# Finding 18 columns of node rows instead of 14 on TensorE, from two float32r parts

**Profiler page.** The page is one execution under the profiler, slowest core; times in us unless marked ns, Lnnn a source line. Parts: engine busy times, 40 slices in busy tenths (PEclk is TensorE's granted clock), DMA queues, the critical chain, the costliest instruction groups (busy, mean ns, idle before and its releaser), DMA issues.

```text
span 7914.0 us, 77431 instructions
## 1 busy us (share of the span) xinstructions
PE 5415.2 (68%) x27115; PEld 2803.9 (35%) x27148; DVE 5484.0 (69%) x8259; ACT 2058.4 (26%) x3765; POOL 5700.7 (72%) x6014
## 2 busy tenths in 40 slices
PE   0009999999999999976756555655555555555553
PEld 0005555555555555543322222222222222222223
DVE  8437766776677667765557777777777777777772
ACT  0000100110011001115633344333334333333441
POOL 5777777777777777745357777777777777777776
PEclk9999999999999999988877666666666666666665
DMA  4412222222222222228965555555555555555552
GB/s 106 115 45 52 50 58 48 48 52 56 48 48 56 51 48 48 58 56 338 396 213 165 165 165 169 166 163 165 164 165 165 167 168 164 165 163 164 165 168 61
DMA packets 392057, 995.10 MB, mean 126 GB/s; under 512 B 171574, under 2 KB 220003, under 8 KB 371060
## 3 DMA queue, kind: packets, MB, share of 16 engines
q0 software_dynamic: 244128, 525.43, 28.3%
q1 hardware_dynamic: 147539, 464.72, 15.9%
HBM read 593.27 MB, written 395.35 MB: 125 GB/s over the span
## 4 chain that ended last, share of the span: by engine, by line
PE 30%; DVE 28%; POOL 22%; DMA 10%; issue 9%; ACT 1%; DVEq 0%; POOLq 0%; SPq 0%; ACTq 0%
PE ps L1008 28%; POOL arena L708 20%; DVE arena L1560 9%; DMA arena<-layer_rows,edge_row_index 6%; DMA layer_rows<-arena 3%; DVE arena L1522 2%; DVE aggregate_nodes L1520 2%; DVE arena L1555 2%; DVE arena L1351 2%; DVE h_nodes L1359 2%; DVE arena L1335 2%; DVE ps L1327 1%; DVE h_nodes L1554 1%; POOL dst_score_at_starts L744 1%; DVE arena L1362 1%
## 5 line engine op out<-in xcount | busy, mean ns | idle before, releaser
L708 POOL DMA_INDIRECT arena<-layer_rows,edge_row_index x5508 | 5218.1, 947 | 1768.0 <-issue 1717.4
L1008 PE MATMUL ps<-arena 128*128 128x396 bf16 (+1 forms) x10752 | 2736.6, 336 | 0.0
L1008 PE MATMUL ps<-h_nodes,arena 128*128 128x396 bf16 (+1 forms) x5376 | 1806.4, 336 | 0.0
L1095 PE MATMUL ps<-arena,weights_and_zeros 128*128 128x384 bf16 (+1 forms) x2144 | 818.3, 382 | 1195.5 <-ACT aggregate_nodes L929 1195.5
L1008 PEld LDWEIGHTS ps<-arena 128*128 128x128 bf16 x10752 | 1044.1, 98 | 784.7 <-issue 18.8
L1359 DVE TENSOR_TENSOR h_nodes<-ps,h_nodes 128x429 f32<-128x429 f32 x672 | 604.9, 900 | 808.7 <-PE ps L1008 808.7
L1560 DVE COPY_PREDICATED arena<-ps,arena 128x3072 f32<-128x3072 uint32 (+2 forms) x405 | 904.1, 2232 | 29.3 <-DVE arena L1522 1.8
L1095 PE MATMUL ps<-h_nodes,weights_and_zeros 128*128 128x384 bf16 (+1 forms) x2144 | 815.5, 380 | 0.0
L1095 PE MATMUL ps<-weights_and_zeros 128*128 128x384 bf16 (+1 forms) x2144 | 808.5, 377 | 0.0
L1095 PEld LDWEIGHTS ps<-arena,weights_and_zeros 128*128 128x128 bf16 x2144 | 237.1, 111 | 1429.9 <-ACT aggregate_nodes L929 1230.9
L1008 PEld LDWEIGHTS ps<-h_nodes,arena 128*128 128x128 bf16 x5376 | 523.8, 97 | 405.5 <-issue 9.1
(11 more groups left out here) (283 smaller groups left out, 6621.1 us busy)
## 6 DMA issues: line engine op xcount, KB each, us to landing
layer_rows<-arena SPq DMA_DIRECT2D x98, 1601.5 KB, 8.2
layer_scans<-weights_and_zeros SPq DMA_DIRECT2D x134, 768.0 KB, 4.1
arena<-layer_rows,edge_row_index POOLq DMA_INDIRECT x5508
layer_scans<-arena SPq DMA_DIRECT2D x52, 1054.0 KB, 4.2
y_in_h_at_starts<-weights_and_zeros SPq DMA_DIRECT2D x52, 1023.0 KB
weights_and_zeros<-y_in_h_at_starts SPq DMA_DIRECT2D x134, 396.0 KB, 4.1
layer_rows<-weights_and_zeros SPq DMA_DIRECT2D x49, 64.0 KB
edge_row_index<-row_of_edge SPq DMA_DIRECT2D x134, 12.0 KB
```

Of the source, the lines that this page charges most:

```text
L708: pool.indirect_dma_start(tile, None, table, bass.IndirectOffsetOnAxis(ap=index, axis=0)) \
L1008: ins = nc.tensor.matmul(found[col % 2][:, 0:wide], onehot[n % 2][:, a, c * P:(c + 1) * P], tparts[i][:, a, 0:wide], start=a == 0 and i == ...
L1095: ins = nc.tensor.matmul(found1[e][:, 0:wide * D], onehot1[:, a, e * P:(e + 1) * P], rows, start=a == 0 and i == 0, stop=a == LOWS - 1 and ...
```

**Starting point.**

- time, median of 3 runs: 7908.54 us (7907.69 to 7913.15)
- the profiled execution: span: 7914.0 us (no other time of it is recorded)
- PE matmul busy: 5415.2 us, 68%
- DVE busy: 5484.0 us, 69%
- ACT busy: 2058.4 us, 26%
- POOL busy: 5700.7 us, 72%
- chain that ended last, by line: PE L1008 28%, POOL L708 20%, DVE L1560 9%

**Reference program.**

```python
s_src = h @ attn_w[:d]
s_dst = h @ attn_w[d:]
e = s_src[src] + s_dst[dst]
e = jnp.where(e >= 0, e, LEAKY_SLOPE * e)
m = jax.ops.segment_max(e, dst, num_segments=N)
ex = jnp.exp(e - m[dst])
denom = jax.ops.segment_sum(ex, dst, num_segments=N)
alpha = ex / denom[dst]
out = jax.ops.segment_sum(h[src] * alpha[:, None], dst, num_segments=N)
```

**Change tried.** TensorE finds 18 columns of a group and GpSimd gathers 44. The table is held in two float32r parts (four bytes a value) instead of three bf16 parts, so a column takes 8 x 2 matmuls, and the one-hot matrices are float32r as well. The table is stored feature by feature: the candidates of one feature lie side by side, 12 of them, or 14 in the two taller slices (13 and a zero). The pick therefore reads and writes in the same order, where before it wrote with a stride of 13 values. The buffers of the pick move to another tile. The second layer keeps its three bf16 parts.

```diff
-PC, BATCH, PARTS0 = 14, 4, 3
+PC, BATCH, PARTS0, PARTS1 = 18, 4, 2, 3
...
-TW = HIGHS * FP + 1
+HT = HIGHS + HIGHS % 2
+TAIL0 = 6
...
+        def rounded(name, shape, of, at):
+            return nc.alloc_sbuf_tensor_at(name, shape, fp32r, offset=nc.lookup_mloc(of).addr + 4 * at)
...
-        onehot = [take([LOWS, BATCH * P // 2], bf16) for _ in range(2)]
-        tparts = [take([LOWS, TW // 2], bf16) for _ in range(2)]
...
+        onehot = [rounded(f"onehot{i}", [P, LOWS, BATCH * P], arena, place_at[0] + i * LOWS * BATCH * P)
+                  for i in range(2)]
...
+        heads = [rounded("part_high", [P, HEAD], shared, 0), rounded("part_low", [P, HEAD], h, 0)]
+        tails = [rounded(f"part_tail{i}", [P, TAILS], arena, place_at[0] + i * TAILS) for i in range(PARTS0)]
...
+        def part_of_low(i, a):
+            if a < TALL:
+                return part_tall(i)[:, a, :, :]
+            if a < TAIL0:
+                return part_wide(i)[:, a - TALL, :, :]
+            return part_tail(i)[:, a - TAIL0, :, :]
...
-        found = [ps[:, 6 + i, 0:HIGHS * FP] for i in range(2)]
+        found = [ps[:, 6 + i, 0:HT * FP].rearrange("p (c a) -> p c a", a=HT) for i in range(2)]
...
-                    wide = (HIGHS if a < TALL else HIGHS - 1) * FP
+                    wide = HT if a < TALL else HIGHS - 1
                     for i in range(PARTS0):
-                        ins = nc.tensor.matmul(found[col % 2][:, 0:wide], onehot[n % 2][:, a, c * P:(c + 1) * P],
-                                               tparts[i][:, a, 0:wide], start=a == 0 and i == 0,
+                        ins = nc.tensor.matmul(found[col % 2][:, :, 0:wide], onehot[n % 2][:, a, c * P:(c + 1) * P],
+                                               part_of_low(i, a), start=a == 0 and i == 0,
                                                stop=a == LOWS - 1 and i == PARTS0 - 1)
...
-                v.tensor_tensor(picked[col % 2].rearrange("p c a -> p a c"), found[col % 2].rearrange("p (a c) -> p a c", c=FP),
-                                spread(high0[g % 2][:, i, :], wide), ALU.mult).then_inc(s_picked, 1)
+                v.tensor_tensor(picked[col % 2], found[col % 2][:, :, 0:HIGHS],
+                                high0[g % 2][:, i, :].unsqueeze(1).to_broadcast([P, FP, HIGHS]),
+                                ALU.mult).then_inc(s_picked, 1)
```

More of the change, by code:

```diff
@@ L17 @@
 fp16 = mybir.dt.float16
+fp32r = mybir.dt.float32r
 u32 = mybir.dt.uint32
@@ L231, in build, with part_tall, part_wide, part_tail @@
         m0 = take([2, K + 1])
[L232 to L236, removed]
-        onehot = [take([LOWS, BATCH * P // 2], bf16) for _ in range(2)]
-        tparts = [take([LOWS, TW // 2], bf16) for _ in range(2)]
[L239 to L242, removed]
+        place_at[0] = -(-place_at[0] // 8) * 8
+        onehot = [rounded(f"onehot{i}", [P, LOWS, BATCH * P], arena, place_at[0] + i * LOWS * BATCH * P)
+                  for i in range(2)]
+        place_at[0] += 2 * LOWS * BATCH * P
+        HEAD = TALL * FP * HT + (TAIL0 - TALL) * FP * (HIGHS - 1)
+        TAILS = (LOWS - TAIL0) * FP * (HIGHS - 1)
+        heads = [rounded("part_high", [P, HEAD], shared, 0), rounded("part_low", [P, HEAD], h, 0)]
+        tails = [rounded(f"part_tail{i}", [P, TAILS], arena, place_at[0] + i * TAILS) for i in range(PARTS0)]
+        place_at[0] += PARTS0 * TAILS
+        assert place_at[0] <= LOW - NB * K * F0 and HEAD <= WC and HEAD <= J * D and TAILS % 8 == 0
+        def part_tall(i):
+            return heads[i][:, 0:TALL * FP * HT].rearrange("p (a c b) -> p a c b", a=TALL, c=FP)
+        def part_wide(i):
+            return heads[i][:, TALL * FP * HT:HEAD].rearrange("p (a c b) -> p a c b", a=TAIL0 - TALL, c=FP)
+        def part_tail(i):
+            return tails[i][:, :].rearrange("p (a c b) -> p a c b", a=LOWS - TAIL0, c=FP)
+        def part_of_low(i, a):
[4 more added lines that the diff above has]
+            return part_tail(i)[:, a - TAIL0, :, :]
+        spare0 = agg[:, :, :].rearrange("p j c -> p (j c)")
         picked = [spare0[:, i * HIGHS * FP:(i + 1) * HIGHS * FP].rearrange("p (c a) -> p c a", c=FP) for i in range(2)]
@@ L245, in build @@
         high0 = [spare0[:, i * PC * HIGHS:(i + 1) * PC * HIGHS].rearrange("p (k a) -> p k a", a=HIGHS) for i in range(2)]
+        spare0 = spare0[:, 2 * PC * HIGHS:]
+        ct = spare0[:, 0:3 * P]
+        cy, cn, cd, cf = (spare0[:, lo * P:hi * P] for lo, hi in ((3, 4), (4, 5), (5, 7), (7, 8)))
         tab = agg[:, :, :].rearrange("p j c -> p (j c)")[:, 0:J * F0].rearrange("p (j c) -> p j c", c=F0)
@@ L1092, in base @@
                         wide = HIGHS if a < TALL else HIGHS - 1
-                        for i in range(PARTS0):
+                        for i in range(PARTS1):
                             rows = table1[i][:, a:a + LOWS * (wide - 1) + 1:LOWS, :]
                             ins = nc.tensor.matmul(found1[e][:, 0:wide * D], onehot1[:, a, e * P:(e + 1) * P], rows,
-                                                   start=a == 0 and i == 0, stop=a == LOWS - 1 and i == PARTS0 - 1)
+                                                   start=a == 0 and i == 0, stop=a == LOWS - 1 and i == PARTS1 - 1)
                     ins.then_inc(s_found1, 1)
@@ L1356, in pick @@
                 col = (g - NB) * PC + i
-                wide = [P, HIGHS, FP]
                 v.wait_ge(s_found, col + 1)
-                v.tensor_tensor(picked[col % 2].rearrange("p c a -> p a c"), found[col % 2].rearrange("p (a c) -> p a c", c=FP),
-                                spread(high0[g % 2][:, i, :], wide), ALU.mult).then_inc(s_picked, 1)
+                v.tensor_tensor(picked[col % 2], found[col % 2][:, :, 0:HIGHS],
+                                high0[g % 2][:, i, :].unsqueeze(1).to_broadcast([P, FP, HIGHS]),
+                                ALU.mult).then_inc(s_picked, 1)
                 v.wait_ge(s_picked, col + 1)
@@ L1369, in _ @@
             v.wait_ge(s_tab, 16)
-            wide, tall = slice(0, LOWS * (HIGHS - 1)), slice(LOWS * (HIGHS - 1), J)
-            tab_wide = tab[:, wide, 0:FP].rearrange("p (b a) c -> p a b c", a=LOWS)
-            tab_tall = tab[:, tall, 0:FP]
+            tab_low = tab[:, 0:LOWS * (HIGHS - 1), 0:FP].rearrange("p (b a) c -> p a c b", a=LOWS)
+            tab_tall = tab[:, 0:LOWS * (HIGHS - 1), 0:FP].rearrange("p (b a) c -> p a c b", a=LOWS)[:, 0:TALL, :, :]
+            tab_last = tab[:, LOWS * (HIGHS - 1):J, 0:FP]
             for i in range(PARTS0):
[L1374 to L1377, removed]
+                corner = part_tall(i)[:, :, :, HIGHS - 1]
+                pieces = ((part_tall(i)[:, :, :, 0:HIGHS - 1], tab_tall), (part_wide(i), tab_low[:, TALL:TAIL0, :, :]),
+                          (part_tail(i), tab_low[:, TAIL0:LOWS, :, :]), (corner, tab_last))
+                done(v.tensor_copy(part_tall(i)[:, :, :, HIGHS], zeros[:, 0:TALL * FP].rearrange("p (a c) -> p a c", a=TALL)))
+                for to, of in pieces:
+                    ins = v.tensor_copy(to, of)
+                done(ins)
                 if i < PARTS0 - 1:
-                    v.tensor_tensor(tab_wide, tab_wide, of_wide, ALU.subtract)
-                    done(v.tensor_tensor(tab_tall, tab_tall, of_tall, ALU.subtract))
+                    for to, of in pieces:
+                        ins = v.tensor_tensor(of, of, to.bitcast(fp32), ALU.subtract)
+                    done(ins)
             v.tensor_copy(identh[:, :], ident[:, :]).then_inc(s_parts0, 1)
```

**After the run.** The changed kernel takes 8069.58 us (8069.06 to 8072.09) against 7909.22 us (7907.69 to 7913.15): ratio 1.02, 95% interval 1.0188 to 1.0213. It is 160 us slower. The profiled execution has a span of 8070.3 us.

What follows compares the result with a forecast made beforehand. Gathers 54.9, TensorE 50 to 53 and VectorE 52 us a group all fit under 56; with 2 to 4 us of waits it took 57.5, saving 48 x 3.2, about 150 us: 7755 us, 8 in 10 between 7655 and 7870.

Steps and rivals of the forecast that it cites:

- The 44 gathers: GpSimd's share of a first-layer group after the change: 44 x 1.248 us, 54.9 us, from 59.9 us for 48.
- some 2 to 4 us a group: First layer: TensorE must wait for the two result buffers while scan and weighing hold up the picks, 2 to 4 us.
- TensorE's group: First layer: 288 finding matmuls in place of 336, about 50 to 53 us a group if they stream at the same pace.
- VectorE's column: First layer: multiply 600 ns and comparison about 600 ns with four-byte output, 2.4 us a column in all.
- its group: VectorE's work in a first-layer group: 43 us for 18 columns, 52 us with the rest.
- The multiply: VectorE's multiply in the first layer: 600 ns once it writes in order, from 900 ns.
- the way to slower: First layer: float32r streams at half the pace, some 100 us a group, about 9750 us in all; slower overall 0.19.
- the 57.5 it took: First-layer group time taken for the forecast: 57.5 us; 48 groups x 3.2 us, about 150 us saved.

**Why the prediction was wrong.**

- **Main cause.** TensorE's path, with its waits for VectorE, set the pace, and the gathers that the change had shortened did not. A group took 63.9 us where it had taken 60.7: 55.4 of matmuls at full clock (with the small ones that spread the codes of the next four columns), 6.1 of TensorE waiting for VectorE, 2.4 of low clock after those waits. The 44 gathers alone would have allowed 54.9 (44 x 1.248). With 16 columns and nothing else different the kernel took 7834.95 us, 0.9904 of the kernel before; with 14, 7858.18; with 18, 8069.58. The number of columns turned a gain into a loss of 160 us, not the format. Waits and low clock were there with 16 columns too, 9.9 us a group against 8.5; the last two columns put 6.2 us of matmuls on that path to save 2.5 us of gathers.
- **Why the two engines can't hide each other.** In undisturbed columns TensorE needs 3.02 us and VectorE 2.59 (one mark-and-pick to the next, 2024.96 to 2027.55 us), so VectorE makes up 0.43 us a column, under 8 us in 18. Its own block of a group, scores 2.46, weighing 2.26, scan 4.57 and codes 1.11, is 10.40 us. Before, a TensorE column took 4.11 us and VectorE's work for it about 2.4 (900 + 600 + 2 x 440 ns), so VectorE gained 1.7 us on each, and two result buffers held 8 us. Now they hold 6, and when VectorE is ahead it can only wait.
- **It is the block, not the amount.** With 4.07 us of the scan left out the kernel fell to 7895.03 us, by 175 us; with 9.4 us of comparisons taken off VectorE all along the columns it fell only to 7955.87 us, by 114 us. A microsecond of the block was worth 0.84 us of a group (3.4 of 4.07), one of the comparisons 0.26 (2.4 of 9.4).
- **The step that failed: a wait of "some 2 to 4 us a group".** The forecast named this mechanism, the scan and the weighing holding up the picks while TensorE has only two result buffers, but sized it by these buffers alone. The waits measured 6.1 us a group. Most of them (226.1 of 249.8 us) are for the next one-hot matrices, which are finished behind the scan or the weighing.
- **A term that was missing: the clock.** After the waits of 6 us TensorE came back at a granted clock of 0.50, 1.2 GHz, and after those of 4 us between 2000 and 2500 us it was there within half a microsecond. That cost 2.4 us a group, against at most 0.7 before the change. The slow matmuls are on the chain of waits (32 in 8.49 us, where half of a 64-matmul stretch of 12.07 is 6.04). With the scan left out, two groups whose longest wait was 1.90 us went on at a clock of 1.00, so part of the gain there is the clock's. What the time would be without the drop alone was not tried.
- **Two terms were small.** TensorE's group was put at 50 to 53 us and is 55.4: a 396-column matmul starts every 0.18 us and not every 0.167. The float32r weight loads are nearly back to back (195 ns each, busy 2232 of TensorE's 2350 us in the stretch; in bf16 98 ns, 1435 of 2528), but that they set the 0.18 us was not tried apart. VectorE's column was put at 2.4 us and is 2.59, since the comparison takes 0.705 us (half of a pair's 1.41), not 0.6; its group was put at 52 us and is 56.4. The multiply was right, 603 ns for 600.
- **What held.** The pace of float32r is near that of bf16 and not half of it, so the way to slower that the forecast had named did not happen; another did. (The float32 matmul of 1089 ns on which it rested is one of the second layer, where the mean granted clock was 0.69.) The gathers left the path. With half of the matmuls left out the kernel took 7813.82 us in one run, 58.4 us a group, so TensorE's pace alone is not the limit either: VectorE, busy 95% there, is close behind.
- **In one sum.** The forecast's own terms for TensorE, 50 to 53 and 2 to 4, add up to 52 to 57 us; the 57.5 it took lies half a microsecond above that, and it doesn't say why. Against the upper ends, 57, there came 2.4 us more of matmuls, 2.1 more of waits and 2.4 of low clock: 63.9.
- **Not tried.** A third result buffer, one-hot matrices two batches ahead, or the scan cut into pieces between more columns would each attack the block; no run shows what they are worth.

The Trainium skill, page TensorE: Matmul & The Clock Gate, section Weight-path perf modes, says that fast weight load is off for FP32 inputs and measured at about twice the speed where it is on. The loads of this case fit, 195 ns in float32r against 97 to 98 in bf16; but whether float32r counts as FP32 in that rule no run here shows by itself.

**What to carry to other kernels.**

When three engines are balanced, a change that takes work from one of them shouldn't be summed engine by engine: look at how long the slowest single block of the consumer is, and how much time the buffers between the two engines hold after the change. Faster producers hold less time in the same number of buffers. Where a split of work between engines can be turned, try the settings between the old and the new; here the curve was 7858, 7835 and 8070 us for 14, 16 and 18 columns.

**What the hardware showed that was not expected.**

- A VectorE comparison of 512 values from PSUM costs 479 ns with bf16 output and 747 ns with float32r output; back to back 0.44 and 0.705 us. With the output alone put back to bf16 it took 480 ns again.
- A multiply of 429 float32 values took 900 ns when it wrote with a stride of 13 values, and 603 ns when it wrote in order. The order of the mask and the tiles changed with it, so the stride is the likely cause and not shown alone.
- Float32r matmuls of 396 columns start every 0.18 us at full clock against 0.167 in bf16, with weight loads of 195 ns, nearly back to back, against 98 ns.
- After a wait of 5.96 us TensorE ran at a granted clock of 0.50 (2029 to 2034 us), after one of 4.01 us too (2213 to 2218 us). The 32 matmuls after the first took 8.49 us in place of 6.04, 2.45 us on top of the wait.
